# Decay tables and first weights of the second layer, prepared in another turn of the feed-forward

## The chip, the cores and the metric

One Trainium2 chip, one of its cores. The metric is the time of one execution on the device in microseconds (us), as a median over runs. The engines are named as the profile names them: PE (TensorE's matrix multiplies) with PEld (its weight loads), DVE (VectorE), ACT (ScalarE), POOL (GpSimd) and SP (SyncE, which here only issues DMAs).

## The reference, cut to what matters

A transformer of two layers, 2048 tokens of width 256, all in float32. Each layer is a modulated layer norm, an attention, a second modulated norm and a feed-forward, both with gated residuals.

```
x = x + ga * L0_attn(norm(x))                 # causal softmax attention, 16 heads
x = x + gb * L0_ffn(norm(x))                  # routed: base projection + low-rank experts
x = x + ga * L1_attn(norm(x))                 # linear attention with decay, 16 heads of 128
x = x + gb * L1_ffn(norm(x))                  # ternary weights

# L0_ffn
h = silu(x @ rw1.T + rb1); logits = (h @ rw2.T + rb2)[:, :16] + gates
topv, topi = top_k(logits, 2); sm = softmax(topv); coeff[rows, topi] = sm
base = x @ W.T + bias; xa = einsum('ni,eri->ner', x, A)
out = base + einsum('ner,eor->no', xa * coeff[:, :, None], B)

# L1_attn: per head a slope s, blocks of tokens
q_decay = exp(-s * arr); k_decay = exp(-s * (BLOCK - arr)); block_decay = exp(-s * BLOCK)
diag_decay = where(idx >= 0, exp(-s * idx), 0)
```

The kernel works the second layer's attention in blocks of 128 tokens, which is the same sum.

## The kernel before, in words

Four stages stand one behind the other: the first layer's attention (up to about 570 us of the span), its feed-forward (`routed_ffn`), the second layer's attention (`decay_layer`) and its feed-forward (`ternary_ffn`). The change is inside `routed_ffn`.

`routed_ffn` works on four groups of 512 tokens (`GROUPS`, `GN`), one in a turn. Ahead of turn 0 a block of its own makes the first group's input; there SP issues the loads, and behind them those of the class `Ahead` (`load`, L1212): the slopes, the norm weights, the table of steps and `raw`, the first two heads' weights of the second layer (128 x 2048). Then comes turn 0 (`first=True`), a loop over turns 1 and 2, turn 3 (`last=True`), and a block that finishes group 3. Each turn is a block in which every engine has a list of its own, and it ends with a barrier of all engines and a clearing of semaphores: nothing of the next turn begins before all engines have finished.

What a turn does, in the order of dependence: PE multiplies the hidden layer of the router (L1091) and ACT takes the sigmoid of it (`sig`, L1067); DVE forms `r1` (L1129); PE makes the logits of the router (L1102, L1103); DVE copies them (L1135), finds the best two (L1138, L1141) and their differences `gap` (L1142, L1143); ACT takes their sigmoid (`sm`, L1073); DVE makes the table of coefficients (L1150, L1153). Except in the last turn it then adds the attention's output of the next group (L1000, L1003) and takes the moments of its norm (L121, L124), of which ACT makes the deviation (L137). DVE weighs the experts' inputs with the coefficients, `wxa`, four instructions on a PSUM operand each (L1159), and normalizes (L131). PE turns `wxa` (L1112), ACT copies that out of PSUM (`wxaT`, L1078), PE turns the normalized rows (L143) and multiplies the experts' outputs (L1120). Beside this PE has independent multiplies, the output projection of the attention (L991) and the base projection (L1086, four instructions ahead of the logits and twelve behind them).

The preparation that the change moves has two halves. `first_high` is on ACT's list: it waits for `small`, makes the decay tables of the first two heads (six `Exp`, L1217 to L1219) and gives the semaphore `dec`; it waits for `raw` and copies it, rounded, to `ahead_wh` (L1226), which gives `wh`. `first_low` is on POOL's list: it waits for three of the loads, halves the norm weights (L1231), negates the slopes (L1232, which gives `small`), waits for `wh`, and subtracts the rounded weights from `raw` to get the remainder `ahead_wl` (L1234), which gives `wl`. ACT needs a table load when it goes from `Sigmoid` to `Exp` or to `Sqrt`; the compiler puts them in.

In `decay_layer` DVE waits for `dec` as its first instruction (L1792) and PE for `wl` ahead of its first projection (L94), which has two norms' groups ahead of it.

Of the kernel before, what the change touches and what calls it, by code (L numbers as in the profile page):

```python
# [925 lines left out]
def routed_ffn(nc, bank, x, attn, ident, eps, mods, gates, ins, ahead):  # L926
# [3 lines left out]
    with ExitStack() as c:  # L930
# [40 lines left out]
        def take_attention(a, g):  # L971
            nc.scalar.copy(stage[:], attn[:, bass.ds(g * GT, GT), :]).then_inc(sem["stage"], 1)
# [9 lines left out]
        def copy_attention(a):  # L982
            for k in range(KD):
                a.wait_ge(sem["atr"], k + 1)
                nc.scalar.copy(aT[:, k, :], bank[k][:]).then_inc(sem["aT"], 1)
# [72 lines left out]
        def turn(g, first=False, last=False):  # L1058


            with nc.Block() as block:
                @block.scalar
                def _(a):
                    if not last:
                        take_attention(a, g + 1)
                    a.wait_ge(sem["h1"], 1)
                    nc.scalar.activation(sig[:], bank[2][0:RHID, :], ACT.Sigmoid, bias=rb1[:]).then_inc(sem["sig"], 1)  # L1067
                    if not last:
                        copy_attention(a)
                    if first:  # L1070
                        ahead.first_high(a)
                    a.wait_ge(sem["gap"], 1)
                    nc.scalar.activation(sm[:], gap[:], ACT.Sigmoid).then_inc(sem["sm"], 1)  # L1073
                    if not last:
                        norm.scalar_std(nc, a, sem)
                    for k in range(KD):
                        a.wait_ge(sem["wtr"], k + 1)
                        nc.scalar.copy(wxaT[:, k, :], bank[2 + k][:]).then_inc(sem["wxaT"], 1)  # L1078
                    if not last:
                        norm.modulate(nc, a, None, sem, hT, factor, shift)  # L1080
# [82 lines left out]
                        norm.normalize(nc, v, chain, sem, rows(g + 1))  # L1163
                        norm.modulate(nc, None, v, sem, hT, factor, shift)

                if first:
                    @block.gpsimd
                    def _(gp):
                        ahead.first_low(gp)
            sem.clear()  # L1170

        turn(0, first=True)
        with nc.Fori(1, GROUPS - 1) as g:
            turn(g)
        turn(GROUPS - 1, last=True)
        with nc.Block() as block:
            @block.vector
# [1034 lines left out]
```

## Time and profile before

| | before |
|---|---|
| median of 3 runs | 1561.82 us |
| lowest and highest run | 1552.51, 1565.74 us |
| the profiled execution | 1560.66 us |
| its span, first to last instruction | 1559.0 us |
| mean granted PE clock | 0.95 |
| busy: PE, PEld, DVE, ACT, POOL | 1435.3, 1071.7, 956.0, 770.6, 419.8 us |

The four turns lie between 592 and 696 us of the span. A row of the timeline gives start and duration in microseconds, engine, line, operation, the tiles written and read, the count of instructions merged in it, and in brackets how long the engine was idle before it and who released it. `PEq L70` there is the barrier between blocks. PEclk is the clock granted to PE as a share of its full rate of 2.4 GHz: 1.00 is 2.4 GHz, 0.50 is 1.2 GHz, and a value between them says that the stretch holds some of each.

### The profile page before, as it was taken

Reading aid. Unit: us, or ns where it says so; the run is one execution under the profiler, and the core shown is the slowest. Engines: PE = TensorE matmul, PEld = TensorE weight load, DVE = VectorE, ACT = ScalarE, POOL = GpSimd, SP = SyncE. Lnnn points to the kernel's source line nnn. Section 1 sums busy time; section 2 is a strip of 40 time slices with the busy share of each in tenths; the row PEclk is TensorE's granted clock in tenths of the full one; section 3 lists DMA queues with packets and bytes.
Section 4 is the critical chain, followed back from the end, with each engine's and each line's share of the span. In section 5 each row is a group of like instructions: output and inputs, shape, how many; then the busy total and the mean of one; then the engine's idle time right before and its main releaser. Section 6 shows DMA issues by size and latency. Waiting matters only on the chain. (4 is left out here: it accounts for less than half of the span.)

```text
span 1559.0 us, 27795 instructions
## 1 busy us (share of the span) xinstructions
PE 1435.3 (92%) x10514; PEld 1071.7 (69%) x10514; DVE 956.0 (61%) x1861; ACT 770.6 (49%) x1461; POOL 419.8 (27%) x374
## 2 busy tenths in 40 slices
PE   3789999999999977977999999998999999998797
PEld 1455554444444435646899899998989999998676
DVE  5787888888998315654454545353665747457453
ACT  1123557777787853315553535455343534343453
POOL 3100000101100111002351615343261625343352
PEclk8897989999999987997999999999999999999899
DMA  4153100301100010002010100101020111102000
GB/s 170 54 182 113 32 2 2 84 3 43 42 1 3 2 64 1 0 1 88 1 38 11 50 6 19 41 15 48 21 66 12 41 41 35 52 1 82 28 27 27
DMA packets 32114, 60.36 MB, mean 39 GB/s; under 512 B 6259, under 2 KB 16244, under 8 KB 29940
## 3 DMA queue, kind: packets, MB, share of 16 engines
q1 hardware_dynamic: 31988, 58.64, 11.3%
q8 instruction: 84, 1.38, 0.4%
q14 instruction: 42, 0.34, 0.1%
HBM read 42.63 MB, written 15.73 MB: 37 GB/s over the span
## 5 line engine op out<-in xcount | busy, mean ns | idle before, releaser
L767 DVE TENSOR_REDUCE ra_pm<-psum 128x1 f32<-128x512 f32 (+3 forms) x640 | 347.3, 605 | 52.4 <-PE psum L851 30.1
L815 ACT ACTIVATE ra_prob<-psum 128x512 f32<-128x512 f32 (+3 forms) x640 | 304.3, 533 | 103.6 <-PE psum L875 98.5
L893 PE MATMUL psum<-ra_prob,vg 128*32 128x256 f32 (+2 forms) x2176 | 174.3, 395 | 1.6 <-POOL ra_prob L746 1.1
L841 PE MATMUL psum<-kst,qst 48*128 48x512 f32 (+3 forms) x894 | 168.3, 420 | 7.1 <-DVE ra_pm L767 6.2
L94 PE MATMUL psum<-h1h,ahead_wh 128*128 128x512 f32 x384 | 163.2, 425 | 1.6 <-DVE h1l L1784 1.3
L875 PE MATMUL psum<-qst,kst 50*128 50x512 f32 (+3 forms) x640 | 158.3, 447 | 2.0 <-ACT ra_prob L815 1.5
L96 PE MATMUL psum<-h1h,ahead_wl 128*128 128x512 f32 x384 | 153.2, 399 | 0.0
L95 PE MATMUL psum<-h1l,ahead_wh 128*128 128x512 f32 x384 | 152.5, 397 | 0.0
L875 PEld LDWEIGHTS psum<-qst,kst 50*128 50x128 f32 x640 | 74.1, 189 | 90.4 <-ACT ra_prob L815 78.2
L841 PEld LDWEIGHTS psum<-kst,qst 48*128 48x128 f32 x894 | 90.2, 206 | 58.3 <-DVE ra_pm L767 40.4
L1849 DVE TENSOR_TENSOR x<-x,psum 128x512 f32<-128x512 f32 x56 | 38.2, 687 | 139.4 <-PE psum L96 139.4
L1717 POOL TENSOR_TENSOR da_ogl<-da_og,da_ogh 128x512 fp32r<-128x512 f32 x64 | 87.4, 1366 | 117.0 <-ACT da_ogh L1460 116.8
L1714 POOL TENSOR_TENSOR da_ssum<-da_ssum,da_sq 128x512 f32<-128x512 f32 x64 | 84.3, 1318 | 125.1 <-ACT da_sq L1448 125.1
L1433 ACT ACTIVATE da_gT<-psum 128x512 f32<-128x512 f32 x64 | 38.3, 598 | 129.1 <-PE psum L96 129.0
L746 POOL TENSOR_SCALAR_AFFINE_SELECT ra_prob<-ra_prob 128x512 f32<-128x512 f32 x64 | 40.7, 637 | 213.4 <-ACT ra_prob L815 213.3
L1840 DVE TENSOR_TENSOR da_og<-da_oT,da_gT 128x512 f32<-128x512 f32 x64 | 60.1, 939 | 62.0 <-POOL da_ogl L1717 27.1
L1584 PE MATMUL psum<-da_smask,attn 128*128 128x128 f32 x512 | 96.3, 275 | 0.9 <-DVE da_smask L1822 0.9
L1587 PE MATMUL psum<-da_qd,da_state 128*128 128x128 f32 x480 | 92.8, 275 | 0.0
L1433 ACT ACTIVATE attn<-psum 128x512 f32<-128x512 f32 x64 | 38.4, 600 | 103.9 <-PE psum L96 103.8
L1703 POOL TENSOR_TENSOR da_qd<-da_qT,ahead_qdec 128x512 f32<-128x512 f32 x64 | 82.2, 1289 | 27.8 <-ACT da_qT L1433 18.5
L893 PEld LDWEIGHTS psum<-ra_prob,vg 128*32 128x32 f32 x2176 | 43.8, 108 | 65.7 <-ACT ra_prob L815 40.4
L1813 DVE SCALAR_TENSOR_TENSOR da_state<-da_state,ahead_kbdec,psum 128x128 f32<-128x128 f32 x240 | 83.1, 346 | 8.2 <-PE psum L1570 1.9
(253 smaller groups left out, 3105.8 us busy)
## 6 DMA issues: line engine op xcount, KB each, us to landing
qk_parts<-part SPq DMA_DIRECT2D x16, 512.0 KB, 4.6
ahead_raw<-in_wpair SPq DMA_DIRECT2D x8, 1024.0 KB, 5.0
kst<-qk_parts SPq DMA_DIRECT2D x96, 64.0 KB, 2.3
qst<-qk_parts SPq DMA_DIRECT2D x96, 64.0 KB, 2.3
mod_wm<-in_wmod SPq DMA_DIRECT2D x2, 1536.0 KB, 7.9
ternary<-da_tout SPq DMA_DIRECT2D x24, 128.0 KB, 1.9
x<-in_x SPq DMA_DIRECT2D x1, 2048.0 KB, 13.8
x_saved<-x SPq DMA_DIRECT2D x4, 512.0 KB, 4.0
```

The lines of the kernel that those rows point to most:

```text
L94: nc.tensor.matmul(out, a[0], b[0], start=start, stop=False)
L95: nc.tensor.matmul(out, a[0], b[1], start=False, stop=False)
L96: return nc.tensor.matmul(out, a[1], b[0], start=False, stop=stop)
L767: nc.vector.tensor_reduce(pm[:, s % 2, t, 2 * pr + hh, p:p + 1], PM[(at + hh) % MB][:, 0:w], AX.X, ALU.max).then_inc(sem["red"], 1)
L815: nc.scalar.activation(prob[:, b % NB, h, off:GN], ST[e % SB][:, off:GN], ACT.Exp, scale=float(DK) ** -0.5).then_inc(sem["exp"], 1)
L841: last = nc.tensor.matmul(out[hh][:, 0:w], qst[on, gi % 2, pr, cq * GN + t * P:cq * GN + (t + 1) * P], kst[on, gi % 2, pr, p * GN:p * GN + ...
L875: nc.tensor.matmul(ST[(e + hh) % SB][:, off:GN], kst[on, gi % 2, pr, kb * P:(kb + 1) * P], qst[on, gi % 2, pr, cq * GN + off:(cq + 1) * GN ...
L893: last = nc.tensor.matmul(AV[h * VW:(h + 1) * VW, on], vg[:, gi % 2, kb, h, :], prob[:, b % NB, h, on], start=(kb == 0), stop=(kb == GT * ...
L1584: last = nc.tensor.matmul(out, v[:, b, h * D1:(h + 1) * D1], smask[:, n % 2, t, :], start=True, stop=(b == 0))
L1587: last = nc.tensor.matmul(out, state[:, b, :], qd[:, b * P:(b + 1) * P], start=False, stop=True)
L1714: nc.gpsimd.tensor_tensor(ssum[:, cols(j)], ssum[:, cols(j)], sq[:, n % 2, :], ALU.add).then_inc(sem["ssum"], 1)
L1717: nc.gpsimd.tensor_tensor(ogs[1][:, h, cols(j)], og[:, n % 2, :], ogs[0][:, h, cols(j)].bitcast(F32), ALU.subtract).then_inc(sem["ogl"], 1)
```

## The change

Both halves of the preparation go from turn 0 to turn 3. On ACT they stood behind the copies of `aT` and ahead of the wait for `gap`; now they stand behind the sigmoid `sm` and ahead of the copies of `wxaT`. POOL's part is now a part of the block of turn 3. The loads are not moved: they are issued where they were, ahead of turn 0.

```diff
                     nc.scalar.activation(sig[:], bank[2][0:RHID, :], ACT.Sigmoid, bias=rb1[:]).then_inc(sem["sig"], 1)
                     if not last:
                         copy_attention(a)
-                    if first:
-                        ahead.first_high(a)
                     a.wait_ge(sem["gap"], 1)
                     nc.scalar.activation(sm[:], gap[:], ACT.Sigmoid).then_inc(sem["sm"], 1)
-                    if not last:
+                    if last:
+                        ahead.first_high(a)
+                    else:
                         norm.scalar_std(nc, a, sem)
                     for k in range(KD):
                         a.wait_ge(sem["wtr"], k + 1)
...
-                if first:
+                if last:
                     @block.gpsimd
                     def _(gp):
                         ahead.first_low(gp)
```

`first_high` and `first_low`, which both call unchanged:

```
    def first_high(self, a):
        a.wait_ge(self.sem["small"], 1)
        self.decays(0).then_inc(self.sem["dec"], 1)
        a.wait_ge(self.sem["raw"], 16)
        self.nc.scalar.copy(self.w[0][:], self.raw[:]).then_inc(self.sem["wh"], 1)

    def first_low(self, gp):
        for e in ("nw", "slope", "steps"):
            gp.wait_ge(self.sem[e], 16)
        self.nc.gpsimd.tensor_scalar(self.nwh[:], self.nw[:], 0.5, None, ALU.mult)
        self.nc.gpsimd.tensor_scalar(self.sneg[:], self.slope[:], -1.0, None, ALU.mult).then_inc(self.sem["small"], 1)
        gp.wait_ge(self.sem["wh"], 1)
        self.nc.gpsimd.tensor_tensor(self.w[1][:], self.raw[:], self.w[0][:].bitcast(F32),
                                     ALU.subtract).then_inc(self.sem["wl"], 1)
```

## Rows read from the trace of the kernel before

**Rows 1.** windows, turns 0 and 1: stretch, length, busy by engine, PEclk, DMA, GB/s

```profile
592.00:624.70 32.70, 26.69 (x92) 17.74 (x93) 16.29 (x47) 13.95 (x20) 4.99 (x3) 0.81 0.00 1
624.70:650.30 25.60, 23.25 (x92) 15.39 (x92) 16.00 (x53) 7.63 (x12) 0.00 (x0) 0.93 0.00 0
```

**Rows 2.** timeline, ACT, turn 0: start, duration, engine, line, operation, idle before

```profile
598.18 1.28 ACT L1217 ACT_TABLE_LOAD   x1
...
601.03 1.89 ACT L1226 CAST ahead_wh<-ahead_raw 128x2048 fp32r<-128x2048 f32 x1
602.94 1.28 ACT L1073 ACT_TABLE_LOAD   x1
607.64 0.21 ACT L1073 ACTIVATE ff_sm<-ff_gap 128x8 f32<-128x8 f32 x1 [3.42 <-DVE ff_gap L1143]
```

**Rows 3.** timeline, DVE, turn 0

```profile
601.86 0.23 DVE L1135 COPY ff_logit<-psum 128x64 f32<-128x64 f32 x1 [4.67 <-PE psum L1103]
...
603.15 4.38 DVE L1142 TENSOR_TENSOR ff_gap<-ff_top 128x4 f32<-128x4 f32 x1
...
614.27 1.38 DVE L1159 TENSOR_TENSOR ff_wxa<-psum,ff_coef 128x256 f32<-128x256 f32 x4
```

**Rows 4.** timeline, POOL, turn 0

```profile
592.15 0.26 POOL L1231 TENSOR_SCALAR ahead_nwh<-ahead_nw 128x16 f32<-128x16 f32 x1 [23.75 <-SPq L1061]
...
603.00 4.51 POOL L1234 TENSOR_TENSOR ahead_wl<-ahead_raw,ahead_wh 128x2048 fp32r<-128x2048 f32 x1 [10.37 <-ACT ahead_wh L1226]
```

**Rows 5.** instructions of the tile ff_gap: count, min/median/max ns, first and last start

```profile
L1142 DVE TENSOR_TENSOR ff_gap<-ff_top x4: 144/148/4382, 603.1 to 683.5; 128x4 f32<-128x4 f32 x4
```

**Rows 6.** timeline, PE, turn 0 and the first of turn 1

```profile
605.31 5.31 PE L1086 MATMUL psum<-ff_wbase,ff_hT 128*128 128x512 f32 x12
615.71 1.97 PE L1112 MATMUL psum<-ident,ff_wxa 128*128 128x128 f32 x8 [5.08 <-DVE ff_wxa L1159]
...
619.18 4.64 PE L1120 MATMUL psum<-ff_wexp,ff_wxaT 128*128 128x256 f32 x16
624.71 1.90 PE L1091 MATMUL psum<-ff_hT,ff_rw 128*64 128x512 f32 x4 [0.89 <-PEq L70]
```

**Rows 7.** timeline, turn 1: DVE, PE, and PE's first of turn 2

```profile
632.17 0.23 DVE L1135 COPY ff_logit<-psum 128x64 f32<-128x64 f32 x1 [1.04 <-PE psum L1103]
...
642.84 1.09 PE L1112 MATMUL psum<-ident,ff_wxa 128*128 128x128 f32 x8 [0.52 <-DVE ff_wxa L1159]
...
650.36 1.93 PE L1091 MATMUL psum<-ff_hT,ff_rw 128*64 128x512 f32 x4 [1.48 <-PEq L70]
```

**Rows 8.** windows, short stretches of turns 0 and 1 (the eighth figure is PEclk)

```profile
604.00:608.00 4.00, 4.00 (x14) 2.39 (x13) 3.72 (x4) 0.56 (x3) 3.51 (x1) 1.00 0.00 0
...
615.70:619.20 3.50, 3.49 (x17) 3.50 (x18) 1.41 (x5) 1.17 (x2) 0.00 (x0) 0.50 0.00 0
...
632.00:636.00 4.00, 4.00 (x13) 3.29 (x14) 3.43 (x25) 1.49 (x2) 0.00 (x0) 0.64 0.00 0
```

**Rows 9.** timeline, last turn and after it: ACT, DVE and PE

```profile
683.76 0.21 ACT L1073 ACTIVATE ff_sm<-ff_gap 128x8 f32<-128x8 f32 x1 [5.35 <-DVE ff_gap L1143]
...
690.43 1.07 ACT L1078 COPY ff_wxaT<-psum 128x512 f32<-128x512 f32 x2 [6.46 <-PE psum L1112]
...
689.25 0.42 DVE L1159 TENSOR_TENSOR ff_wxa<-psum,ff_coef 128x256 f32<-128x256 f32 x1 [1.29 <-PE psum L1086]
696.02 1.42 DVE L1049 TENSOR_TENSOR ff_res<-psum,gates 128x256 f32<-128x256 f32 x4 [6.34 <-PEq L70]
...
691.55 3.72 PE L1120 MATMUL psum<-ff_wexp,ff_wxaT 128*128 128x256 f32 x16 [0.73 <-ACT ff_wxaT L1078]
...
712.90 0.76 PE L94 MATMUL psum<-h1h,ahead_wh 128*128 128x512 f32 x1 [1.30 <-DVE h1l L1784]
```

**Rows 10.** timeline, second layer: a POOL and a DVE instruction side by side

```profile
763.77 1.30 POOL L1717 TENSOR_TENSOR da_ogl<-da_og,da_ogh 128x512 fp32r<-128x512 f32 x1 [4.16 <-ACT da_ogh L1460]
...
764.25 0.69 DVE L1822 TENSOR_TENSOR da_smask<-psum,ahead_dmask 128x512 f32<-128x512 f32 x1
```

## The prediction

> **What bounds the kernel now.** I began with the windows over single turns of the feed-forward, since the change touches nothing else. Each turn is closed by a barrier, so what counts in it is the one chain from its first instruction to the barrier. Turn 0 lasts 32.7 us and turn 1 25.6 us for nearly the same work, at a mean clock of 0.81 against 0.93, and only turn 0 has POOL busy [rows 1]. PE is busy in most of both, so its share of busy time alone does not tell what is late.
>
> The timeline of each engine tells it. In turn 0 ACT loads a table at 598.18, makes the six exponentials, begins the copy of the weights at 601.03, ends it at 602.92, loads the table of the sigmoid until 604.22, and then stands idle 3.42 us for `gap` until 607.64 [rows 2]. So ACT's own 6 us are not the whole delay. On DVE the two differences are 128x4, and the first of them takes 4.38 us where the same instruction has a median of 148 ns over the four turns [rows 3, 5]. It begins at 603.15 and ends at 607.53. POOL's subtraction of the weights runs from 603.00 to 607.51 [rows 4]. Both ends fall within 0.02 us: the difference reads two SBUF operands, came second, and was held until POOL was through. Behind it wait, in order, the sigmoid `sm`, the coefficients, the next group's residual and norm, and `wxa` at 614.27 [rows 3]. PE has its base projection to cover a part, until 605.31 + 5.31 = 610.62, then nothing until 615.71, an idle time of 5.1 us [rows 6].
>
> The short windows show what this idle time does to PE: the clock is 1.00 at 604 to 608 and 0.50 (1.2 GHz) at 615.7 to 619.2 [rows 8]. The eight transposes of `wxa` take 1.97 us at 615.71 [rows 6] and 1.09 us in turn 1 [rows 7].
>
> **The change part by part.** Removed from turn 0: on ACT two table loads, six exponentials and the copy; on POOL two small operations (the first 0.26 us) and the subtraction of 4.51 us [rows 2, 4]. No DMA moves: the preparation issues none, and SP's queue is unchanged.
>
> First term, the held difference: 4.382 - 0.148 = 4.23 us [rows 5]. Nothing else takes its place at that point. Without the moved work the sigmoid's table is still in ACT when `gap` comes, so `sm` begins about 4.23 us earlier, at 603.4. DVE's work from the coefficients to `wxa` follows without a wait for PE, so it moves along, if PE's results are there: the four `wxa` would run from 610.04 and the fourth begin near 611.1, and the base projection it needs ends at 610.62 [rows 3, 6]. Next in line to be late is that projection, which still comes 0.4 us before it would cost. I take 4.2 us in full.
>
> Second term, the clock: PE's idle time shrinks from 5.1 us to some 0.9 us (610.62 to 615.71 - 4.23 = 611.48). From the transposes to PE's first instruction in the next turn turn 0 needs 624.71 - 615.71 = 9.00 us, and turn 1 needs 650.36 - 642.84 = 7.52 us for the same instructions at the full clock [rows 6, 7]. That is 1.48 us. Its bounds are 0, if the clock falls all the same, and 1.48. Up to 611 us PE's instructions in turn 0 stay as they are, with a clock of 1.00 that nothing touches [rows 8], so I take 1.48 us.
>
> A check from the other side: from the copy of the logits to the next turn, turn 0 needs 624.71 - 601.86 = 22.85 us and turn 1 needs 650.36 - 632.17 = 18.19 us [rows 3, 6, 7], 4.66 us less. Turn 1, however, has a low stretch of the clock early on, 0.64 at 632 to 636 [rows 8], that turn 0 has not. So the difference is a lower value, and it fits 4.23 + 1.48 less a low stretch of about 1 us.
>
> The row shows, then, a clock that falls in turn 1 while PE is busy all the 4 us of that stretch, with no idle time before it [rows 8]. The Trainium skill ("TensorE: Matmul & The Clock Gate", Part 1) ties the fall to PE being idle and the return to its being busy. By that rule alone turn 0 keeps its clock once the gap is gone, and the sum is the 5.7 us below; by the row a fall can come without a gap, and the sum is 4.7 us.
>
> Added to turn 3, on ACT: one table load, the six exponentials and the copy, 602.92 - 598.18 = 4.74 us [rows 2]. `sm` ends at 683.97 and the first copy of `wxaT` begins at 690.43 [rows 9], an idle time of 6.46 us. The preparation ends at 683.97 + 4.74 = 688.71, 1.72 us ahead. Queued behind it on ACT are the two copies of `wxaT`, for which PE's last multiplies wait; they cost nothing so long as the cover of 1.72 us lasts, and one for one beyond that. No further load is added behind: copies ran right behind the exponentials in turn 0, and the load for the square root that opens the next layer is needed from either table.
>
> On POOL: the two small operations at the start of the turn, 2 x 0.26 us, at once, since their loads are issued ahead of turn 0; so `small` is long given. The subtraction runs from 688.71 to 693.22. PE's last multiply ends at 691.55 + 3.72 = 695.27 [rows 9], so the barrier does not wait for POOL, with 2.05 us to spare. `wl` is first wanted at 712.90 and `dec` after the barrier.
>
> What DVE has beside this subtraction is the fourth `wxa` at 689.25, then nothing until 696.02 [rows 9]. It reads one operand from PSUM and one from SBUF. In the trace before, no `wxa` ran beside POOL; the nearest row is a product of the same kinds of operands in the next layer, 0.69 us at 764.25, inside POOL's instruction of 763.77 to 765.07 [rows 10]. So I take nothing. The bounds are 0 and the whole hold, 693.22 - 689.25 = 3.97 us. No gain is possible from this added part, since it releases no one.
>
> Sum: -4.23 - 1.48 + 0 = -5.7 us. The profiled execution took 1560.66 us and becomes 1554.9. The median of the runs is 1.2 us above it, which gives 1556.1; I forecast 1556 as the median.
>
> **The rivals.** (a) The clock gives nothing or falls in turn 0 as it does in turn 1: -4.2 to -4.7 us, a median of 1557 to 1558. For it: the low stretch of turn 1 needed no gap. Against it: turn 0's clock at 604 to 608.
>
> (b) The gain comes and is given back by the clock later. Everything behind turn 0 starts 5.7 us earlier, and the low stretches need not lie where they lay. One like 632 to 636 has 0.36 x 2 x 4 = 2.9 us at the half clock, worth at most 1.4 us; two more of them leave -2.8 us, 1559. They can as well be saved, 1553. For it: the stretches do not come at the same place of each turn's work.
>
> (c) Slower: the hold moves with the subtraction. If the fourth `wxa` has to wait for POOL after all, it waits 3.97 us, and PE then has a gap of 4.5 us ahead of its transposes. It runs them and the experts' multiplies at the half clock, +0.88 us (1.97 for 1.09) and +0.92 us (4.64 for 3.72) [rows 6, 7, 9]. That is +5.8 us, against 4.2 to 5.7 won in turn 0: with a gain of 4.2, 1.5 us slower, 1563.4. It decides if that form of DVE instruction needs what POOL holds and POOL begins ahead of 689.25, which it would by 0.54 us. Against it stands [rows 10].
>
> (d) The change does not do what it says: the 4.38 us are something else's. Then DVE's first difference would remain long in turn 0 without POOL, and only ACT's part would go: as ACT is ready at 604.22 and waits, nothing, 1562. The two equal ends speak against it.
>
> **How the numbers follow.** Forecast 0.48; (a) 0.25; (b) 0.20, both of its directions; (c) 0.04; (d) 0.03. All lie within 6 us below and 2 us above the median before. What widens the range is the measurement: the three runs before span 13.2 us, so a median of three may well lie 4 us off on either side. From the forecast that gives 1550 to 1560; (a) and (b) take the upper end to 1562, and (b)'s saving the lower to 1549. A change of 1%, about 15.6 us, is what a measurement of this kernel can tell from none. No case reaches it, and only the spread of the runs could: faster 0.03, within 1% 0.95, slower 0.02.
>
> **What would show each step.** In the changed profile: L1142 near 0.15 us in all four turns, and no POOL work in turn 0; `sm` some 1.6 us behind the copy of the logits, as in turn 1; turn 0 shorter by 5 to 6 us; its transposes L1112 at 1.09 us and the clock near 1.00 after 611 us (rival (a): 1.97 us). In turn 3: the table load right behind `sm`, the copy of the weights through 1.7 us ahead of `wxaT`, POOL's 4.5 us ending 2 us ahead of PE's last multiply, the fourth `wxa` at 0.4 us (rival (c): over 4 us), and the distance from `sm` to DVE's first instruction behind the barrier unchanged at 12.3 us. I am wrong if turn 0 shrinks by less than 4 us, if turn 3 grows, or if the later stages move by more than 2 us.

## The result, and the profile after

| | before | after |
|---|---|---|
| median of 20 runs each | 1556.12 us | 1550.14 us |
| lowest and highest | 1547.94, 1568.70 | 1541.87, 1562.05 |
| ratio, 95% interval | | 0.9937 (0.9911 to 0.9962) |
| the profiled execution | 1560.66 us | 1543.53 us |
| its span, mean granted PE clock | 1559.0 us, 0.95 | 1541.8 us, 0.961 |

By the ratio the change makes the kernel faster by 0.63%, about 9.8 us, with an interval of 5.9 to 13.9 us. The two medians lie 6.0 us apart and the two means 8.9 us: the runs of each kernel lie in clumps, and a median depends on how many fell into which. The prediction had 5.7 us: the direction was right, and the size lies just under the interval. Its forecast for the median was 1556 us with a range of 1549 to 1562; the 1550.14 us lie at the low end of it, where the prediction had put a saving of the clock. A second comparison, further below, gave 0.9942. The two profiled executions stand 17 us apart, more than either ratio, so the two traces must not simply be subtracted; they are read turn by turn here.

The windows over turns 0 and 1 after the change (columns as in [rows 1]):

```profile
587.00:613.30 26.30, 24.20 (x92) 15.19 (x91) 12.04 (x47) 7.49 (x11) 0.00 (x0) 0.89 0.00 1
613.30:637.50 24.20, 21.65 (x92) 14.18 (x92) 15.84 (x54) 7.61 (x11) 0.00 (x0) 1.00 0.00 0
```

The timeline of ACT, turn 0, against [rows 2]: no exponentials, no copy, and `sm` right behind the difference.

```profile
598.34 0.21 ACT L1071 ACTIVATE ff_sm<-ff_gap 128x8 f32<-128x8 f32 x1 [5.48 <-DVE ff_gap L1143]
```

DVE in turn 0, against [rows 3], and the difference `gap` over all four turns, against [rows 5]:

```profile
596.78 0.23 DVE L1135 COPY ff_logit<-psum 128x64 f32<-128x64 f32 x1 [4.96 <-PE psum L1103]
...
598.08 0.14 DVE L1142 TENSOR_TENSOR ff_gap<-ff_top 128x4 f32<-128x4 f32 x1
...
604.95 1.38 DVE L1159 TENSOR_TENSOR ff_wxa<-psum,ff_coef 128x256 f32<-128x256 f32 x4
```

```profile
L1142 DVE TENSOR_TENSOR ff_gap<-ff_top x4: 142/144/145, 598.1 to 669.5; 128x4 f32<-128x4 f32 x4
```

PE in turn 0, against [rows 6]:

```profile
600.24 5.31 PE L1086 MATMUL psum<-ff_wbase,ff_hT 128*128 128x512 f32 x12
606.39 1.10 PE L1112 MATMUL psum<-ident,ff_wxa 128*128 128x128 f32 x8 [0.84 <-DVE ff_wxa L1159]
...
608.82 3.62 PE L1120 MATMUL psum<-ff_wexp,ff_wxaT 128*128 128x256 f32 x16
613.32 1.90 PE L1091 MATMUL psum<-ff_hT,ff_rw 128*64 128x512 f32 x4 [0.88 <-PEq L70]
```

`sm` begins 1.56 us behind the copy of the logits (596.78 to 598.34), where it was 5.78 us behind before (601.86 to 607.64) [rows 2, 3]. PE is idle 0.84 us instead of 5.08 and does the transposes in 1.10 us instead of 1.97. From the sigmoid of the hidden layer to DVE's first instruction in turn 1, turn 0 takes 613.34 - 590.37 = 22.97 us; before it was 624.74 - 595.73 = 29.01. That is 6.04 us, of which 4.23 is the hold and 1.81 the clock. The 1.81 is a net figure: from the transposes to the next turn it is 2.07 us less (9.00 to 6.93), but the changed kernel entered this turn in a low stretch of the clock and took 0.28 us longer up to the copy of the logits (6.41 us instead of 6.13). But turns 1 and 2, which the change does not touch, also take 24.15 and 24.01 us instead of 25.57 and 25.35: the low stretches of the clock (0.64 in a window of [rows 8]) are gone from them.

The last turn, which now holds the preparation, against [rows 9]:

```profile
669.79 0.21 ACT L1071 ACTIVATE ff_sm<-ff_gap 128x8 f32<-128x8 f32 x1 [5.54 <-DVE ff_gap L1143]
670.02 1.28 ACT L1217 ACT_TABLE_LOAD   x1
...
672.88 1.88 ACT L1226 CAST ahead_wh<-ahead_raw 128x2048 fp32r<-128x2048 f32 x1
676.21 1.07 ACT L1078 COPY ff_wxaT<-psum 128x512 f32<-128x512 f32 x2 [1.45 <-PE psum L1112]
...
674.85 4.51 POOL L1234 TENSOR_TENSOR ahead_wl<-ahead_raw,ahead_wh 128x2048 fp32r<-128x2048 f32 x1 [12.49 <-ACT ahead_wh L1226]
...
675.04 0.42 DVE L1159 TENSOR_TENSOR ff_wxa<-psum,ff_coef 128x256 f32<-128x256 f32 x1 [1.29 <-PE psum L1086]
681.81 1.42 DVE L1049 TENSOR_TENSOR ff_res<-psum,gates 128x256 f32<-128x256 f32 x4 [6.35 <-PEq L70]
...
677.34 3.72 PE L1120 MATMUL psum<-ff_wexp,ff_wxaT 128*128 128x256 f32 x16 [0.73 <-ACT ff_wxaT L1078]
```

The preparation begins behind `sm` and ends at 674.76, 1.45 us ahead of `wxaT`. POOL's subtraction runs from 674.85 to 679.36, and PE's last multiply ends at 681.06. The fourth `wxa` lies inside the subtraction, at 675.04, and takes its usual 0.42 us. Turn 3 lasts 20.31 us, before 20.36: nothing was added.

### The profile page after: what moved, and what is told of

Same layout as the page of the kernel before. It is cut to its first block and busy times, and to the rows that moved or that the text cites. A ratio compares the mean times of both kernels' runs of the same rounds, so it can differ in the third digit from the quotient of the medians.

```text
span 1541.8 us, 27794 instructions
## 1 busy us (share of the span) xinstructions
PE 1419.8 (92%) x10514; PEld 1059.8 (69%) x10514; DVE 952.9 (62%) x1861; ACT 769.2 (50%) x1460; POOL 419.3 (27%) x374
## 5 line engine op out<-in xcount | busy, mean ns | idle before, releaser
L841 PE MATMUL psum<-kst,qst 48*128 48x512 f32 (+3 forms) x894 | 163.7, 408 | 8.0 <-DVE ra_pm L767 6.9
L841 PEld LDWEIGHTS psum<-kst,qst 48*128 48x128 f32 x894 | 86.5, 197 | 59.0 <-DVE ra_pm L767 42.6
```

Source lines behind the costliest of these rows:

```text
L841: last = nc.tensor.matmul(out[hh][:, 0:w], qst[on, gi % 2, pr, cq * GN + t * P:cq * GN + (t + 1) * P], kst[on, gi % 2, pr, p * GN:p * GN + ...
```

## The experiments

**Both kernels once more.** Unchanged copies, 12 runs each on one chip, beside 35 runs of the kernel before.

> The kernel before, unchanged, once more: a second profile, to see what of it belongs to one execution. Time within 0.3% of the kernel before. Theory R (the missing low stretches of the clock in turns 1 and 2 belong to the execution that was profiled): turns 1 and 2 may this time last 24.1 us as after the change, or 25.4 again, while turn 0 stays 6 us longer than after the change. Theory S (the change takes the low stretches out of turns 1 and 2 as well): turns 1 and 2 last 25.4 us again, with a granted clock below 0.95.

> The kernel after, unchanged, once more. Its time against the kernel before: the sum of the prediction gives -5.7 us (ratio 0.9963), the first comparison gave 0.9937 (-9.8 us). Theory S: turns 1 and 2 last 24.2 us each again at a granted clock of 1.00, and the ratio is near 0.9945 (5.7 + 2.8 us). Theory R: at least one of turns 1 and 2 has its low stretch in this profile (25.4 us), or the second profile of the kernel before lacks them; the ratio then tends to 0.996.

Measured: the kernel before 0.9993 (0.9958 to 1.0029) of itself, the kernel after 0.9942 (0.9908 to 0.9976). The lengths of the turns in the two profiled executions of each kernel, each from DVE's first instruction to DVE's first in the next turn, turn 0 from the first sigmoid on:

```
kernel           turn 0  turn 1  turn 2  turn 3    sum   span
before            29.01   25.57   25.35   20.36  100.29  1559.0
before, second    27.41   24.61   24.14   18.66   94.82  1563.2
after             22.97   24.15   24.01   20.31   91.44  1541.8
after, second     23.23   25.32   24.03   18.68   91.26  1561.9
```

So the low stretches come and go from one execution to the next: the kernel after has one in turn 1 the second time, and the second profile of before has almost none. Theory S, in the form that the change always removes them, falls; that they belong to the execution, as theory R has it, fits these four profiles. The four turns are 3.4 to 9.0 us shorter, depending on which two executions are set side by side.

In the second pair turn 0 is only 4.18 us shorter (27.41 to 23.23), although the difference L1142 goes from 4.41 to 0.15 us. PE's transposes begin 2.90 us earlier after the sigmoid, not 4.23, and 1.28 us come behind them. Both executions have a low stretch of the clock over PE's output projection; without the hold DVE then waits for PE, 0.80 us for the projection and 0.38 us ahead of the fourth `wxa` (after, second):

```profile
609.39 5.41 PE L991 MATMUL psum<-ff_wo,ff_aT 128*128 128x256 f32 x16
...
619.99 0.42 DVE L1159 TENSOR_TENSOR ff_wxa<-psum,ff_coef 128x256 f32<-128x256 f32 x1 [0.38 <-PE psum L1086]
```

The spans do not follow the turns. Behind turn 3 the kernel takes 863.0 us before and 860.0 after in the first pair, 864.1 and 866.5 in the second: 3.0 us less and 2.4 us more, in stages that the change does not touch. And most of the 20 us between the two spans of the kernel after is lost ahead of the feed-forward, in the first layer's attention, which the change cannot reach. The windows over it (the eighth figure is PEclk), first of after, then of its second profile:

```profile
150.00:200.00 50.00, 47.85 (x466) 24.35 (x466) 45.95 (x86) 32.78 (x66) 2.97 (x6) 1.00 0.11 33
200.00:300.00 100.00, 97.37 (x1002) 48.26 (x999) 88.52 (x172) 69.27 (x150) 12.91 (x25) 1.00 0.12 34
```

```profile
150.00:200.00 50.00, 48.01 (x393) 25.00 (x394) 38.91 (x73) 25.87 (x53) 2.97 (x6) 0.80 0.11 33
200.00:300.00 100.00, 98.08 (x948) 48.24 (x948) 83.40 (x161) 65.97 (x139) 11.01 (x22) 0.91 0.08 22
```

The first sigmoid of turn 0 begins at 590.37 in the one and at 604.19 in the other. The times follow: the 35 runs of the kernel before lie at 1552.5 to 1556.4 or at 1561.8 to 1568.9, with none between (of the twelve unchanged copies three do lie between, at 1557.9 to 1558.5), so a ratio over some dozen runs also holds the share that each kernel had of the one and the other.

**The cover in the last turn.** The second profile of after shows a last turn of 18.68 us, without a low stretch, and there the cover is another (ACT, POOL, PE):

```profile
687.95 1.88 ACT L1226 CAST ahead_wh<-ahead_raw 128x2048 fp32r<-128x2048 f32 x1
689.84 1.07 ACT L1078 COPY ff_wxaT<-psum 128x512 f32<-128x512 f32 x2
...
689.91 4.52 POOL L1234 TENSOR_TENSOR ahead_wl<-ahead_raw,ahead_wh 128x2048 fp32r<-128x2048 f32 x1 [12.29 <-ACT ahead_wh L1226]
...
689.15 1.09 PE L1112 MATMUL psum<-ident,ff_wxa 128*128 128x128 f32 x8 [0.52 <-DVE ff_wxa L1159]
690.97 3.72 PE L1120 MATMUL psum<-ff_wexp,ff_wxaT 128*128 128x256 f32 x16 [0.73 <-ACT ff_wxaT L1078]
```

The copy of the weights ends at 689.83 and `wxaT` begins at 689.84. It begins 0.69 us behind the transposes, just as it did before (690.43 behind 689.74), so the preparation still costs nothing, but with 0.01 us to spare and not the 1.72 of the prediction or the 1.45 of the first profile. POOL ends at 694.43, 0.26 us ahead of PE's last multiply. The prediction had read its 1.72 us off a turn in which PE's base projection ran partly at the half clock.

**What holds DVE: POOL's subtraction put back in turn 0.**

```diff
+                if first:
+                    @block.gpsimd
+                    def _(gp):
+                        gp.wait_ge(ahead.sem["raw"], 16)
+                        gp.wait_ge(sem["logit"], 1)
+                        nc.gpsimd.tensor_tensor(ahead.w[1][:], ahead.raw[:], ahead.raw[:], ALU.subtract)
```

> The kernel after with one more subtraction on POOL in turn 0, raw minus raw into the tile of the low weights (overwritten in the last turn by the true one), started when PE has the logits; it changes no result. ACT's list is that of after. Theory P (POOL's two-operand read of SBUF holds DVE's difference of two SBUF operands): POOL runs from about the copy of the logits for 4.5 us, the difference L1142 begins 1.3 us behind that copy and is held to POOL's end, 3.2 us; turn 0 is 3.2 us longer than after, or up to 4.7 us with the clock's share, and the whole 3 to 5 us slower than after. Rival (ACT's exponentials and copy made the delay, and the two equal ends were chance): L1142 stays at 0.15 us and the time is that of after.

```profile
609.98 3.60 POOL L1175 TENSOR_TENSOR ahead_wl<-ahead_raw 128x2048 fp32r<-128x2048 f32 x1 [34.51 <-PE psum L1103]
...
611.15 2.44 DVE L1142 TENSOR_TENSOR ff_gap<-ff_top 128x4 f32<-128x4 f32 x1
```

POOL runs until 613.58, and the difference, begun at 611.15, ends at 613.59. With one operand read twice POOL needs 3.6 us and not 4.5, so the hold is 2.3 us, where I had expected 3.2. Turn 0 takes 26.78 us, 3.6 to 3.8 more than after; what goes beyond the hold is a low stretch behind the transposes, with L143 at 1.97 us instead of 1.09 and L1120 at 4.20 instead of 3.62. Ratio to before 0.9981 (0.9951 to 1.0012). ACT's work is not in this turn at all, so the rival falls.

**Four passes, to lift the effect over the spread.** The first layer's attention is left out (a copy of x stands for its output), and the first feed-forward runs four times with its loads and preparation; the output is not the reference's. With the attention most of its spread goes too: five or six runs of one such kernel lie within 2 to 8 us.

```diff
-                rope_front(...)
-                rope_attention(...)
...
+                    nc.vector.tensor_copy(attn[:], x[:])
...
+            for n in range(4):
+                if n:
+                    ahead.sem.clear()
+                routed_ffn(...)
```

> To lift the change above the spread of the runs: the kernel before with the first layer's attention left out (its output is replaced by a copy of x) and the first feed-forward, with its loads and the preparation, run four times over x; the output is not the reference's. It is the base for the next three, which are compared with it and not with the kernel before. About 26 us of modulation, 4 x 128 us of feed-forward and its input, 865 us of the second layer: some 1,405 us. In each pass turn 0 near 27.4 to 29 us from the sigmoid on, with the first difference at 4.4 us.

> The same with the change in every pass. Theory T (all that the change gives is in turn 0: the hold 4.2 us and the clock behind it up to 1.5 us): 4 x 4.2 to 5.7 = 17 to 23 us less than the base with four passes. Theory S (another 3 to 4 us per pass, in turns 1 to 3): 34 to 38 us less. Theory L (the other 3 to 4 us come once, in the second layer, which starts at another point): 21 to 27 us less, and the stretch from the last turn to the end shorter by 3 to 4 us. If T holds, what the whole kernel showed beyond 5.7 us was the draw of clock states among its executions.

One half of the change in four passes: ACT and POOL's two small operations stay in turn 0, POOL's subtraction alone goes to turn 3.

```diff
                 if first:
                     @block.gpsimd
                     def _(gp):
-                        ahead.first_low(gp)
+                        ahead.first_small(gp)
+                if last:
+                    @block.gpsimd
+                    def _(gp):
+                        ahead.first_low(gp)
```

> Four passes, one half of the change: ACT's exponentials and copy stay in turn 0 of each pass, POOL's two small operations too, and only POOL's subtraction goes to the last turn. Theory P (the subtraction alone holds DVE): the sigmoid of the gap waits only for its table, which comes 0.8 us behind the free difference; 3.4 us less per pass and the clock's share, in all 14 to 20 us less than the base. Rival (ACT's 6 us make the delay): no gain.

And the kernel before with PE kept busy while DVE is held:

```diff
                     for t in range(1, GT):
                         base(t)
+                    if first:
+                        for n in range(5):
+                            nc.tensor.matmul(bank[2][:], hT[:, 0, 0:P], wbase[:, 0, :], start=True, stop=True)
                     pe.wait_ge(sem["wxa"], GT)
```

> Four passes of the kernel before with five multiplies of 128x512 (unused) in turn 0 behind the base projection, some 4.3 us that end before the held work releases PE. It takes the clock's share alone. Theory C: transposes of turn 0 at 1.09 us and turn 0 shorter by up to 1.5 us, 0 to 6 us less than the base in four passes, with the difference still at 4.4 us. If the clock's share is larger than I took it, 15 to 20 us less.

```
four passes       median    range              per pass   turn 0          turn 1
before           1393.82  1393.29 to 1397.23              29.14 to 29.28  25.31 to 25.54
filler           1380.25  1379.26 to 1382.45      -3.4    26.96 to 26.98  24.13 to 24.40
subtract moved   1366.45  1365.34 to 1369.22      -6.8    23.54 to 23.57  24.13 to 24.37
after            1367.78  1363.90 to 1371.87      -6.5    22.69 to 23.06  24.15 to 24.37
```

The filler measures the clock's share. It leaves the hold as it was (L1142 at 4.2 to 4.3 us in each pass) and still takes 3.4 us off each: 2.2 us in turn 0, and 1.2 in turn 1. PE's timeline of the third pass, turns 0 and 1, first of before, then with the filler (L1111):

```profile
324.36 1.97 PE L1112 MATMUL psum<-ident,f_wxa 128*128 128x128 f32 x8 [4.89 <-DVE f_wxa L1159]
...
327.82 4.86 PE L1120 MATMUL psum<-f_wexp,f_wxaT 128*128 128x256 f32 x16
...
340.80 5.28 PE L991 MATMUL psum<-f_wo,f_aT 128*128 128x256 f32 x16
```

```profile
312.48 4.46 PE L1111 MATMUL psum<-f_wbase,f_hT 128*128 128x512 f32 x10
317.55 1.09 PE L1115 MATMUL psum<-ident,f_wxa 128*128 128x128 f32 x8 [0.62 <-DVE f_wxa L1162]
...
319.99 3.62 PE L1123 MATMUL psum<-f_wexp,f_wxaT 128*128 128x256 f32 x16
...
331.66 3.72 PE L991 MATMUL psum<-f_wo,f_aT 128*128 128x256 f32 x16
```

With the idle time of 4.89 us the transposes and the experts' multiplies take 1.97 and 4.86 us instead of 1.09 and 3.62, which is 2.1 of the 3.4 us. The rest stands at L991 in turn 1, 16 us later: 5.28 us instead of 3.72, although PE was busy ahead of it but for 0.89 us at the barrier. The windows of the same two stretches of turn 1:

```profile
338.00:343.00 5.00, 5.00 (x22) 4.26 (x22) 3.84 (x20) 0.53 (x2) 0.00 (x0) 0.76 0.00 0
343.00:347.00 4.00, 4.00 (x15) 2.98 (x15) 3.09 (x12) 0.96 (x1) 0.00 (x0) 0.88 0.00 0
```

```profile
329.00:334.00 5.00, 5.00 (x28) 4.43 (x28) 3.90 (x20) 0.67 (x2) 0.00 (x0) 1.00 0.00 0
334.00:338.00 4.00, 4.00 (x14) 2.40 (x13) 3.76 (x11) 0.83 (x1) 0.00 (x0) 1.00 0.00 0
```

All four passes of before have this second fall, and not one of the twelve passes of filler, moved and after has it in turn 1. That looks as if it followed from turn 0's idle time, but two things speak against it. First, it begins as PE ends the router's eight short multiplies, of 16 columns each (L1102, L1103; sixteen entries, 2.6 us), and so do the others: in the sixteen traces of this study sixteen low stretches begin in turns 1 to 3 between 0.7 us before and 1.2 us behind the end of these multiplies, and only two elsewhere, both behind an idle time of 2.4 us in a run further below. Every turn has these multiplies, and most turns have no fall there. Second, one of the other twelve passes without the idle time, the fourth of the run with warm-up multiplies below (four_warm), has this very fall, with a turn 1 of 25.31 us and L991 at 5.27:

```profile
435.70:438.10 2.40, 2.40 (x17) 2.21 (x16) 1.64 (x2) 0.00 (x0) 0.00 (x0) 1.00 0.00 0
438.10:441.50 3.40, 3.40 (x10) 2.74 (x11) 2.72 (x22) 1.49 (x2) 0.00 (x0) 0.50 0.02 5
```

```profile
438.33 5.27 PE L991 MATMUL psum<-f_wo,f_aT 128*128 128x256 f32 x16
```

In the whole kernel, before_second and subtract_turn0 have 3.42 and 3.15 us of idle time in turn 0 and no such fall in turn 1, and after_second has the fall without the idle time. So the idle time is neither needed for it nor enough. The work of these turns is the same and only its place in time differs; that the place decides is argued here, not shown. The 1.2 us are what the filler gave back in this setting, not a fixed cost of an idle time.

Moving the subtraction alone gives as much as the full change. ACT's half costs 0.5 to 0.9 us in turn 0, as reckoned (`sm` waits 0.8 us longer for its table). What the full change wins by it, it loses again in two of its four passes, where turn 3 takes 20.3 instead of 18.7 us for a low stretch, again at the router's multiplies; the base has 18.7 in all four.

**Ten fillers.** The first try at the filler, in the whole kernel, had ten multiplies.

> The kernel before with ten multiplies of 128x512 on PE in turn 0 behind the base projection, into a bank that the transposes overwrite: they fill some 4.3 us of the 5.1 us in which PE is idle while DVE is held. Their product is used by nothing. Theory C (the idle time costs the clock): the transposes of turn 0 at 1.09 us instead of 1.97, turn 0 shorter by 1.5 us, the hold of 4.38 us unchanged. If theory S holds by way of turn 0's clock, turns 1 and 2 also fall to 24.2 us and the whole is 4.3 us faster than before; if not, 1.5 us. Rival (the clock falls whatever PE does there): transposes at 1.97 us, turn 0 as long as before or longer.

```profile
619.76 8.75 PE L1111 MATMUL psum<-ff_wbase,ff_hT 128*128 128x512 f32 x20
628.35 1.04 PE L1115 MATMUL psum<-ident,ff_wxa 128*128 128x128 f32 x8
```

I had sized it wrong: a multiply of 128x512 in float32 is two entries here and takes 0.87 us, so ten took 8.75 us and put the transposes off by 3.7 us: they begin 11.75 us behind the sigmoid of the gap (616.60 to 628.35), where it was 8.07 us in [rows 2, 6]. They ran at the full clock. Turn 0 took 30.10 us, and the time stayed that of before, 1.0000 (0.9967 to 1.0033).

**Writes on POOL over the same difference.** In four passes of after, turn 0 has two memsets of 128x2048 on POOL behind the logits.

```diff
+                        gp.wait_ge(sem["logit"], 1)
+                        for n in range(2):
+                            nc.gpsimd.memset(ahead.w[n][:].bitcast(F32), 0.0)
```

> Four passes of the changed kernel with two memsets of 128x2048 on POOL in turn 0, started when PE has the logits: some 3.5 us that lie over DVE's difference but only write SBUF, to tiles that the last turn overwrites. Theory P (what holds DVE is POOL's reading; a write does not): L1142 at 0.15 us and the time of four_after, 1367.8 us, within 1.5 us. Rival (any work of POOL on SBUF holds a DVE instruction with two SBUF operands): L1142 held over 2 us in each pass, 9 to 20 us slower than four_after.

```profile
295.25 1.80 POOL L1176 MEMSET ahead_wh<- 128x2048 f32 x1 [36.71 <-PE psum L1103]
297.00 1.83 POOL L1176 MEMSET ahead_wl<- 128x2048 f32 x1
...
296.46 0.14 DVE L1142 TENSOR_TENSOR f_gap<-f_top 128x4 f32<-128x4 f32 x1
...
296.60 0.49 DVE L1146 CAST f_topf<-f_topi 128x8 f32<-128x8 uint32 x1
297.12 1.84 DVE L1150 TENSOR_SCALAR f_coef<-f_iota,f_topf,f_sm 128x16 f32<-128x16 f32 x8
```

1366.68 us against 1367.78: no loss that the time shows. (The two were run on different chips; the kernel before had 1565.36 and 1566.11 us beside them.) The difference takes 0.14 us inside a memset. POOL's reading is what held it. This is how the Trainium skill ("SBUF — State Buffer", Who interferes with whom) puts it: an instruction of DVE with two SBUF inputs contends with one of POOL that reads SBUF, and not with one that only writes. The trace agrees, with 0.14 us beside the memset and 4.38 us beside the subtraction.

But two other instructions of DVE were held by the memsets, which I had not looked for. The cast L1146 takes 0.48 to 0.49 us in turn 0 of all four passes, and ends with the first memset; without a memset it takes 0.16. The first of the eight L1150 takes 1.74 us instead of 0.29 and ends 0.03 us behind the second memset, and the eight together 1.84 us instead of 1.69. Turn 0 lasts 22.9 to 23.4 us in this run, against 22.7 to 23.1 in four_after; its turn 3 has no low stretch in any of the four passes, where four_after's has two, and that hides the loss.

**The cover, used up.** Four passes of after with the copy on ACT done twice.

```diff
+        self.nc.scalar.copy(self.w[1][:], self.raw[:]).then_inc(self.sem["wh"], 1)
         self.nc.scalar.copy(self.w[0][:], self.raw[:]).then_inc(self.sem["wh"], 1)
...
-        gp.wait_ge(self.sem["wh"], 1)
+        gp.wait_ge(self.sem["wh"], 2)
```

> Four passes of the changed kernel, with the copy of the weights on ACT done twice in the last turn (first into the tile of the low weights, which POOL then overwrites). It uses up the cover: the preparation on ACT ends 1.9 us later, 0.2 to 0.4 us behind the point at which wxaT can be copied, and POOL's subtraction ends at about PE's last multiply. If the cover was as the traces say, 0 to 0.5 us per pass, within 3 us of four_after in all. If ACT or POOL was already setting the end of the last turn, 1.9 us per pass, 7.6 us slower.

```profile
377.91 1.89 ACT L1227 CAST ahead_wh<-ahead_raw 128x2048 fp32r<-128x2048 f32 x1
379.71 1.05 ACT L1078 COPY f_wxaT<-psum 128x512 f32<-128x512 f32 x2
...
379.88 4.50 POOL L1235 TENSOR_TENSOR ahead_wl<-ahead_raw,ahead_wh 128x2048 fp32r<-128x2048 f32 x1 [14.42 <-ACT ahead_wh L1227]
...
380.81 5.38 PE L1120 MATMUL psum<-f_wexp,f_wxaT 128*128 128x256 f32 x16 [2.40 <-ACT f_wxaT L1078]
...
386.94 1.42 DVE L1049 TENSOR_TENSOR f_res<-psum,gates 128x256 f32<-128x256 f32 x4 [9.68 <-PEq L70]
```

1373.55 us, 5.8 more than four_after, where I had expected 3 at most. `wxaT` comes 1.7 us later, PE is idle 2.40 us ahead of its last multiplies and does them at a mean granted clock of 0.68, in 5.38 us instead of 3.72. Turn 3 lasts 22.0 us in two passes, against 18.7 at the full clock, and 20.5 and 20.7 in the two that have the router's low stretch, against 20.3. So the second copy costs 3.3 us where the turn is at the full clock and 0.2 to 0.4 us where it is not: the cover in a turn at the full clock is nil, and what goes beyond it costs twice the 1.7 us by which it exceeds it, not one for one as the prediction had it.

**Keeping PE awake behind the last turn.** Five multiplies in the closing block and five ahead of the second layer's first transposes, in four passes and in the whole kernel after.

```diff
+            @block.tensor
+            def _(pe):
+                for n in range(5):
+                    nc.tensor.matmul(bank[0][:], hT[:, 0, 0:P], wbase[:, 0, :], start=True, stop=True)
...
+                for n in range(5):
+                    nc.tensor.matmul(bank[0][:], ident[:], x[:, 0:2, :].rearrange("p t d -> p (t d)"), start=True, stop=True)
                 turn_rows(0)
```

> Four passes of the changed kernel, with five unused multiplies on PE in the closing block of each pass and five more ahead of the first transposes of the second layer: PE is idle there for 11 us, and its clock at 1.2 GHz when the second layer begins. The first transposes at 1.09 us instead of 1.97 and the first projections of the second layer at the full clock: 1 to 3 us less once, at the second layer; each closing block may win as much again in the input stage of the next pass. In all 1 to 6 us less than four_after. If the fillers come late, the first transposes start later and the gain is gone.

> The whole changed kernel with the same ten unused multiplies. 1 to 3 us less than the kernel after if the second layer's start is bound by PE's clock, which against the kernel before is a ratio of 0.992 to 0.995; no difference from after if DVE's norm sets that start.

```profile
509.82 1.09 PE L1521 MATMUL psum<-ident,da_smask 128*128 128x128 f32 x8 [0.87 <-DVE da_smask L1785]
513.03 1.86 PE L1521 MATMUL psum<-ident,da_oT 128*128 128x128 f32 x8 [2.11 <-DVE da_oT L1785]
```

Four passes: 1364.68 us (1363.16 to 1365.35) against 1367.78 (1363.90 to 1371.87), with overlapping ranges and on different chips. The whole kernel: 0.9924 (0.9891 to 0.9957) of before, median 1546.78 us, the lowest ratio of the study but not told apart from after's. The first transposes run at 1.09 us; then PE waits 2.11 us for DVE's norm, the next take 1.86, and the first projection 0.77 us as without the fillers.

**The filler and the half change in the whole kernel.**

> The whole kernel before with the five unused multiplies in turn 0 that took 3.4 us per pass off the base of four passes. If the clock's share is the same in the whole kernel, 3.4 us less than before, ratio near 0.998, turn 0 near 27 us and turn 1 near 24.2 us with the difference still at 4.4 us. At an equal mean clock its time should be that of before (the gain is all clock), where the kernel after stood 3.3 to 3.9 us lower.

> The whole kernel with only POOL's subtraction moved to the last turn, ACT's part left in turn 0. Four passes put it level with the full change (6.8 against 6.5 us per pass). Theory T: ratio to before 0.9955, as the full change would have without the draw of clock states; turn 0 near 23.6 us, turn 1 near 24.2 us, turn 3 at 18.7 us. If the full change won 9.5 us by something that only ACT's move brings, this one stays at 6 us or less below before.

Filler: 0.9950 (0.9924 to 0.9977), about 7.8 us, with turns of 26.98, 24.45, 24.14 and 18.66 us, and the hold still 4.15 us. Subtraction moved: 0.9948 (0.9914 to 0.9982), about 8.1 us, with turns of 23.57, 24.16, 24.19 and 18.73. The filler is worth more than its 3.4 us of four passes, though its interval begins at 3.6 us. At an equal mean clock I had expected its time to be that of before; by my estimate, a straight line through time and mean clock of the 22 runs of before beside it, it lies 0.6 us lower, within the scatter of the runs. The half change is at least as good as expected; its interval holds the 6.8 us of the four passes, as those of after hold 6.5.

## Why the prediction was right or wrong

**The hold, first term: right in its cause.** L1142 is at 0.15 us in all four turns, and a subtraction put back without ACT's work brings the hold back, to within 0.02 us of POOL's end. The 4.23 us arrived in full in the first pair of traces; in the second only 2.90 reached the transposes, because PE was next in line. The prediction had named that (the base projection, "0.4 us before it would cost") and taken it at nothing. That for this instruction only POOL's reading matters, I had not separated; the memsets did.

**The clock, second term: the step that failed, in its size.** I took 1.48 us, as the difference from the transposes to the next turn, with 0 to 1.48 as bounds. The runs show 3.4 us per pass in the filler experiment, and 1.8 us net in turn 0 of the first pair of traces. The term was too small for two reasons. The first stands in the rows: my 7.52 us of turn 1 were not the same work at the full clock, since PE waits 1.48 us at the barrier behind turn 1 and only 0.89 us at the one behind turn 0 [rows 6, 7]. Without these 0.59 us the difference is 2.07 us, and the changed turn 0 has just that tail (613.32 - 606.39 = 6.93 us); the filler gave 2.2 us there. The second is that the gain is not confined to turn 0: 1.2 us of the 3.4 lie in turn 1. I had seen its low stretch, took it as fixed, and even used it as a check, calling the 4.66 us a lower value. The upper bound should have held the clock loss of all four turns [rows 1, 8]. With 4.2 and 3.4 the sum is 7.6 us; the four passes give 6.5, because turn 3 now sometimes has the low stretch.

**What the rule and the row made of it.** The prediction set the rule of the Trainium skill ("TensorE: Matmul & The Clock Gate", Part 1), by which the clock falls with idle time, against the row of turn 1, where it fell without. The row was right to be kept: the fall begins at the router's short multiplies with PE busy, in turns with and without an idle time before. The rule alone explains the slow transposes of turn 0, not these falls. What decides in which turn they come is not settled, so the share of turn 1 in the gain was not to be foreseen from the rows, and its sign was luck.

**The last turn, taken at nothing: right in the price, wrong in the cover.** Turn 3 has 20.31 us after 20.36, and 18.68 after 18.66 in the second pair. The cover of 1.72 us on ACT and 2.05 on POOL was that of a turn with a low stretch, where it measured 1.45 and 1.70 us after the change; at the full clock it is 0.01 and 0.26 us. That nothing was added in the second profile hung on 0.01 us, which was luck.

**Rival (a)** (the clock gives nothing or falls in turn 0) is refuted by the transposes at 1.09 to 1.10 us in every profile after. **Rival (b)** (the clock gives back or saves later) is what happened, on the saving side in the first pair (turns 1 and 2, 2.8 us) and on the other in the second (turn 1, 0.7 us longer). Its argument was wrong, though: the stretches do come at the same place of a turn's work, at the router's multiplies in turns 1, 2 and 3 of the trace before. **Rival (c)** (the hold moves to the fourth `wxa`) is refuted at 675.04. **Rival (d)** fell with the subtraction put back.

**The later stages.** The prediction called itself wrong if they moved by more than 2 us. They moved by 3.0 us down in the first pair of traces and 2.4 us up in the second. In the first pair it is the clock in the second layer, 0.66 at 729 to 739 us before and 1.00 at 715 to 725 us after, each some 33 us behind turn 3.

**The whole.** The turns explain 3.4 to 9.0 us between single executions and 6.5 us on average over four passes. The comparisons of the whole kernel gave 9.8 (5.9 to 13.9) and 9.0 us (3.8 to 14.4). What is above 6.5 is not settled. The likeliest place is the clock outside the turns: in the attention, ahead of the feed-forward, it makes a difference of 14 us, and behind the turns one of 2 to 3 us; but the change in full, the half of it and the filler all came out 1.3 to 4.4 us better in the whole kernel than in four passes, which speaks a little against chance alone. No run here separates the two.

## What to carry to other kernels

When an instruction of one engine has thirty times its usual duration and ends with one of another engine, that hold is the price, and moving the holder away is enough: here POOL's subtraction alone gave the whole gain in four passes. Low stretches of PE's clock in later, unchanged turns can come or go when work moves; bound the clock's term by all of them, or fill the idle time with unused multiplies and see what comes back. Before two stretches are compared as the same work, compare their waits too: here 0.59 us of a barrier hid in the difference. And a cover read in one execution is that of its clock state: read it in a second profile before calling it slack.

## What the runs showed of the hardware that was not expected

- A `tensor_tensor` of DVE with two operands in SBUF, 128x4: 0.14 us beside a memset of POOL, 2.44 and 4.38 us beside a subtraction, each of these to within 0.02 us of POOL's end.
- The memset does hold other instructions of DVE, in all four passes: a cast of 128x8, SBUF to SBUF, takes 0.48 to 0.49 us instead of 0.16 and ends with the first memset, and the first `tensor_scalar` of 128x16 takes 1.74 us instead of 0.29 and ends with the second, to within 0.03 us.
- PE's clock falls while PE is busy: sixteen low stretches in turns 1 to 3 begin where the router's eight multiplies of 16 columns end (between 0.7 us before and 1.2 us behind it). In the case shown the granted clock is 1.00 while they run and 0.50 in the stretch behind. Most turns run through the same multiplies without a fall.
- The attention of the first layer runs at a granted clock of 1.00 or of 0.80 to 0.91 from 150 to 300 us, from one execution to the next; in the two profiles of after the first sigmoid of the feed-forward then comes at 590.37 and at 604.19 us.
